# The third quarter of W: split where it lies and turned by DMA, and W's second half loaded ahead of tiles 4 and 5

**Trace summary.** One profiled execution on the slowest core, in us unless ns is written; L12 is line 12 of the kernel. 1 busy time (PEld: TensorE's weight loads), 2 busy tenths in 40 slices (PEclk: granted clock), 3 DMA queues, 4 the chain that ended last, 5 costly groups with the idle time before them and its releaser, 6 DMA issues.

```text
span 408.2 us, 6599 instructions
## 1 busy us (share of the span) xinstructions
PE 399.1 (98%) x1948; PEld 190.5 (47%) x1948; DVE 340.0 (83%) x510; ACT 335.2 (82%) x549; POOL 264.2 (65%) x396
## 2 busy tenths in 40 slices
PE   7999999999999999999999999999999999999994
PEld 7744444444444444444444444444444444444443
DVE  5998899998887878878888887887888888997765
ACT  4996877887787787787788799988798799998663
POOL 4685687687765666666676576576566667576353
PEclk9999999999999999999999999999999999999998
DMA  8959537849998979999898999998998999999845
GB/s 221 306 117 222 144 67 191 156 142 195 198 240 153 250 148 203 205 180 256 129 254 143 204 243 211 227 202 197 197 245 156 252 170 204 232 211 213 159 108 103
DMA packets 178484, 78.07 MB, mean 191 GB/s; under 512 B 105228, under 2 KB 169228, under 8 KB 178444
## 3 DMA queue, kind: packets, MB, share of 16 engines
q1 hardware_dynamic: 177068, 76.96, 90.7%
q10 hardware_dynamic: 1376, 0.66, 0.7%
HBM read 36.18 MB, written 16.78 MB: 130 GB/s over the span
## 4 chain that ended last, share of the span: by engine, by line
PE 91%; SPq 3%; DVE 3%; DMA 1%; issue 1%; ACT 0%; DVEq 0%
PE py L1110 14%; PE ph L1092 13%; PE ph L1098 13%; PE ph L1093 13%; PE pz L1098 13%; PE pz L1092 13%; PE pz L1093 13%; SPq L355 2%; DMA w_natural<-in_L_attn_Wh_dram 1%; SPq L351 1%; DVE stats L798 0%; DVE h_first L929 0%; DVE unscale L813 0%; DVE n_q L847 0%; SPq L419 0%
## 5 line engine op out<-in xcount | busy, mean ns | idle before, releaser
L548 POOL TENSOR_SCALAR a<-a 128x512 f32<-128x512 f32 x63 | 41.5, 659 | 87.0 <-ACT a L698 84.6
L1092 PE MATMUL ph<-x_hi,w_hi 128*128 128x512 f16 (+1 forms) x256 | 95.9, 376 | 0.8 <-DVE w_lo L842 0.8
L1092 PE MATMUL pz<-x_hi,w_hi 128*128 128x512 f16 (+1 forms) x256 | 95.9, 376 | 0.0
L1093 PE MATMUL pz<-x_hi,w_lo 128*128 128x512 f16 (+1 forms) x256 | 95.8, 376 | 0.0
L1093 PE MATMUL ph<-x_hi,w_lo 128*128 128x512 f16 (+1 forms) x256 | 95.8, 376 | 0.0
L543 POOL TENSOR_TENSOR out_sb<-out_sb,x_again 128x512 f32<-128x512 f32 x56 | 86.6, 1551 | 13.6 <-DMA x_again<-in_L_attn_x_dram 7.6
L693 ACT ACTIVATE z<-pz,cols,unscale 128x512 f32<-128x512 f32 x63 | 48.9, 775 | 48.2 <-PE pz L1098 48.2
L873 DVE TENSOR_TENSOR n_lo<-xn,n_hi 128x512 f16<-128x512 f32 x58 | 43.0, 742 | 33.4 <-ACT n_hi L625 33.3
L1098 PE MATMUL pz<-x_lo,w_hi 128*128 128x512 f16 (+1 forms) x264 | 66.0, 373 | 0.0
L1098 PE MATMUL ph<-x_lo,w_hi 128*128 128x512 f16 (+1 forms) x264 | 66.0, 373 | 0.0
L1110 PE MATMUL py<-x_q,kq 128*128 128x512 bf16 x256 | 64.1, 379 | 0.0
(11 more groups left out here) (107 smaller groups left out, 525.6 us busy)
## 6 DMA issues: line engine op xcount, KB each, us to landing
x_ring<-in_L_attn_x_dram SPq DMA_DIRECT2D x14, 1024.0 KB, 8.2
x_again<-in_L_attn_x_dram SPq DMA_DIRECT2D x56, 256.0 KB, 5.1
out_dram<-out_sb SPq DMA_DIRECT2D x56, 256.0 KB, 5.0
x_ring<-in_L_attn_x_dram SPq DMA_DIRECT2D x16, 256.0 KB, 4.9
out_dram<-x_ring SPq DMA_DIRECT2D x4, 256.0 KB, 4.1
w_natural<-in_L_attn_Wz_dram SPq DMA_DIRECT2D x4, 128.0 KB, 3.6
w_natural<-in_L_attn_Wh_dram SPq DMA_DIRECT2D x4, 128.0 KB, 4.0
kern<-in_L_ffn_kernel_dram SPq DMA_DIRECT2D x1, 512.0 KB, 7.1
```

Source lines behind the costliest of these rows:

```text
L1092: pe.matmul(dst, w_hi[:, w, kb, cut], x_hi[:, slot, tiles, kb], start=(kb == 0), stop=False)
L1093: pe.matmul(dst, w_lo[:, w, kb, cut], x_hi[:, slot, tiles, kb], start=False, stop=False)
```

**Timings so far.**

| | kernel before |
|---|---|
| device time, median of 3 runs | 410.03 us |
| the profiled execution | 410.04 us, span 408.2 us |
| TensorE matmuls busy | 399.1 us (98%) |
| VectorE (DVE) busy | 340.0 us (83%) |
| ScalarE (ACT) busy | 335.2 us (82%) |
| GpSimd (POOL) busy | 264.2 us (65%) |
| chain of waits that ended last | PE 91%, SP's queue 3%, DVE 3%, DMA 1% |
| from 10 to 20 us | PE 9.55, DVE 9.40, ACT 9.46, POOL 6.61 us busy |
| from 20 to 30 us | PE 9.21, DVE 9.80, ACT 9.90, POOL 8.19 us busy |
| from 30 to 40 us | PE 10.00, DVE 9.26, ACT 6.61, POOL 6.02 us busy |

**Computes.**

```python
def reference(x, Wz, bz, Wh, bh, kernel, s_in, s_k, bias):   # x (4, 2048, 512) f32; Wz, Wh (512, 512) f32
    xn = _layernorm(x, axis=-1)
    z = sigmoid(einsum('btd,ed->bte', xn, Wz) + bz)
    h_tilde = einsum('btd,ed->bte', xn, Wh) + bh
    log_a = log(1.0 - z + 1e-08)
    b = z * h_tilde
    h = _parallel_scan_affine(log_a, b)          # h_t = a_t * h_(t-1) + b_t, a = exp(log_a)
    x_q = (xn.astype(bf16).astype(f32) / s_in[0]).astype(float8_e4m3fn)
    k_q = (kernel.astype(f32) / s_k[0]).astype(float8_e4m3fn)
    y = dot(x_q.astype(f32), k_q.astype(f32)) * (s_in[0] * s_k[0])
    return x + h + (y.astype(bf16) + bias)
```

**Modification.** Quarter 2 of W takes the way of quarter 3. ACT writes its scaled high parts in the natural layout, DVE its low parts, both into the slot of n_q that group 0 needs later, and two transposing DMAs write w_hi and w_lo. Step 2 waits for both of them before its first matmul. POOL's two scalings of quarter 2, the splits from PSUM by ACT and DVE, and TensorE's two turns of quarter 2, are gone. The loads of quarters 2 and 3 of Wz and Wh are issued ahead of those of x's tiles 4 and 5. The lists of ACT and DVE are put in another order: the measuring (mean and variance) of tiles 4 and 5 comes after the splits of quarter 1, and ACT's gate of step 0 and high part of tile 4 come later.

```diff
--- before.py
+++ after.py
@@ -196,7 +196,7 @@
         w_turned = sem("w_turned")
         w_part_ready = sem("w_part_ready")
         w_low_part_ready = sem("w_low_part_ready")
-        w_part_turned = sem("w_part_turned")
+        w_part_turned = [sem(f"w_part{i}_turned") for i in range(2)]
         w_hi_ready = sem("w_hi_ready")
         w_lo_ready = sem("w_lo_ready")
         bias_row_ready = sem("bias_row_ready")
@@ -304,9 +304,9 @@
 
             return ph[:, 3] if (w, eb) == (1, 1) else py[:, w]
 
-        def w_part(low):
-
-            return n_q[:, 1, 2 * low:2 * low + 2].bitcast(F16)
+        def w_part(eb, low):
+
+            return n_q[:, eb - 2, 2 * low:2 * low + 2].bitcast(F16)
 
         def b_of(s, tiles=slice(0, TT)):
             return flat(ph[:, s % GATE_SLOTS, tiles])
@@ -366,11 +366,10 @@
                 sp.wait_ge(ready, count)
                 sp.dma_start_transpose(to[:, 1, tiles].rearrange("p t k c -> p (t k) c"), flat(of[:, 1, tiles])).then_inc(turned, 16)
 
-            def turn_w_part(low, ready):
-                eb = EB - 1
+            def turn_w_part(eb, low, ready):
                 to = (w_hi, w_lo)[low][:, :, :, eb * P:(eb + 1) * P].rearrange("p w k c -> p (w k) c")
-                sp.wait_ge(ready, 2)
-                sp.dma_start_transpose(to, flat(w_part(low))).then_inc(w_part_turned, 16)
+                sp.wait_ge(ready, 2 * (eb - 1))
+                sp.dma_start_transpose(to, flat(w_part(eb, low))).then_inc(w_part_turned[eb - 2], 16)
 
             def turn_hi(g):
                 i = g % 2
@@ -419,10 +418,10 @@
                 sp.dma_start(rows.rearrange("b (i e) -> b i e", i=QUADS),
                              line.rearrange("(i b e) -> b i e", i=QUADS, b=EB)).then_inc(rows_loaded, 16)
             load_w(1, 1, 2)
+            load_w(0, 2, EB)
+            load_w(1, 2, EB)
             load_tile(4)
             load_tile(5)
-            load_w(0, 2, EB)
-            load_w(1, 2, EB)
             load_tile(6)
             load_tile(7)
             load_group(2)
@@ -440,8 +439,9 @@
                     if s == STORE_STEP[g]:
                         store(g)
                 if s == 1:
-                    turn_w_part(0, w_part_ready)
-                    turn_w_part(1, w_low_part_ready)
+                    for eb in (2, 3):
+                        turn_w_part(eb, 0, w_part_ready)
+                        turn_w_part(eb, 1, w_low_part_ready)
                     turn_first(x_hi, n_hi, n_hi_ready, 2, 0, first_hi_turned)
                     turn_first(x_lo, n_lo, second_lo_ready, 2, 0, first_lo_turned)
                     turn_first(x_hi, n_hi, n_hi_ready, 4, 1, first_hi_turned)
@@ -567,8 +567,6 @@
             scales_of(4, 2)
             normalise(4)
             normalise(5)
-            scale_w(0, 2)
-            scale_w(1, 2)
             second_low_part(4)
             gate(0)
             scales_of(6, 2)
@@ -634,10 +632,9 @@
                 nc.scalar.activation(wnat[:, eb, w], wnat[:, eb, w], ACT.Copy,
                                      scale=row_inv[:, w, eb:eb + 1]).then_inc(w_scaled_by_act, 1)
 
-            def scale_and_split_w(w):
-                eb = EB - 1
+            def scale_and_split_w(w, eb):
                 act.wait_ge(row_inv_ready, eb + 2)
-                nc.scalar.activation(w_part(0)[:, w], wnat[:, eb, w], ACT.Copy,
+                nc.scalar.activation(w_part(eb, 0)[:, w], wnat[:, eb, w], ACT.Copy,
                                      scale=row_inv[:, w, eb:eb + 1]).then_inc(w_part_ready, 1)
 
             def to_bf(t):
@@ -660,8 +657,8 @@
             def cast_q(t):
                 g, i = t // TT, t % TT
                 act.wait_ge(n_f8_ready, t + 1)
-                if i == 0 and g == 1:
-                    act.wait_ge(w_part_turned, 2 * 16)
+                if i == 0 and g < 2:
+                    act.wait_ge(w_part_turned[g], 2 * 16)
                 elif i == 0 and g >= 2:
                     act.wait_ge(q_turned[g % 2], g // 2 * 16)
                 nc.scalar.activation(n_q[:, g % 2, i], n_f8[:, t % 2], ACT.Copy).then_inc(n_q_cast, 1)
@@ -734,19 +731,19 @@
             scale_w(1, 1)
             sum_rows(0, 2)
             split_w(0, 1)
+            sum_rows(1, 2)
             split_w(1, 1)
-            sum_rows(1, 2)
+            to_bf(3)
+            scale_and_split_w(0, 2)
+            scale_and_split_w(1, 2)
             sum_rows(0, 3)
             sum_rows(1, 3)
+            gate(0)
+            scale_and_split_w(0, 3)
+            scale_and_split_w(1, 3)
             high_part(4)
-            gate(0)
-            scale_and_split_w(0)
-            split_w(0, 2)
-            scale_and_split_w(1)
             gate(1)
-            to_bf(3)
             high_part(5)
-            split_w(1, 2)
             to_bf(4)
             high_part(6)
             to_bf(5)
@@ -841,11 +838,10 @@
                 dve.wait_ge(w_hi_ready, 2 * eb + w + 1)
                 v.tensor_tensor(w_lo[:, w, :, cut], w_bank(w, eb), w_hi[:, w, :, cut], ALU.subtract).then_inc(w_lo_ready, 1)
 
-            def scale_and_split_w_lo(w):
-                eb = EB - 1
-                dve.wait_ge(w_part_ready, w + 1)
-                v.scalar_tensor_tensor(w_part(1)[:, w], wnat[:, eb, w], row_inv[:, w, eb:eb + 1],
-                                       w_part(0)[:, w], ALU.mult, ALU.subtract).then_inc(w_low_part_ready, 1)
+            def scale_and_split_w_lo(w, eb):
+                dve.wait_ge(w_part_ready, 2 * (eb - 2) + w + 1)
+                v.scalar_tensor_tensor(w_part(eb, 1)[:, w], wnat[:, eb, w], row_inv[:, w, eb:eb + 1],
+                                       w_part(eb, 0)[:, w], ALU.mult, ALU.subtract).then_inc(w_low_part_ready, 1)
 
             def scale_bh(eb):
                 dve.wait_ge(row_inv_ready, eb + 2)
@@ -996,8 +992,6 @@
             first_low_part(1)
             split_w_lo(1, 0)
             scale_rows(1)
-            measure(4)
-            measure(5)
             dve.wait_ge(cols_turned, 1)
             v.tensor_copy(cols[:], ph[:, 3, 0, 0:3 * EB]).then_inc(cols_ready, 1)
             first_low_part(2)
@@ -1008,17 +1002,19 @@
             scale_bh(1)
             split_w_lo(0, 1)
             split_w_lo(1, 1)
+            measure(4)
             scale_rows(2)
+            measure(5)
+            scale_and_split_w_lo(0, 2)
+            scale_and_split_w_lo(1, 2)
+            scale_rows(3)
             measure(6)
-            scale_rows(3)
+            gate(0)
+            scale_and_split_w_lo(0, 3)
+            scale_and_split_w_lo(1, 3)
             measure(7)
-            gate(0)
-            scale_and_split_w_lo(0)
-            split_w_lo(0, 2)
             scan(0)
-            scale_and_split_w_lo(1)
             measure(8)
-            split_w_lo(1, 2)
             scale_bh(2)
             scale_bh(3)
             measure(9)
@@ -1068,7 +1064,7 @@
                 elif eb == 1:
                     pe.wait_ge(w_scaled_by_act, w + 1)
                 else:
-                    pe.wait_ge(w_scaled_by_pool, (1, 0, 2 + w)[eb])
+                    pe.wait_ge(w_scaled_by_pool, 1)
                 if eb == 1 and w == 1:
                     pe.wait_ge(cols_ready, 1)
                 elif eb >= 1:
@@ -1176,10 +1172,10 @@
             first_half(1, 1, 2).then_inc(ph_done, 1)
             for s in range(1, LAST):
                 g, eb = s // EB, s % EB
-                if s < EB - 1:
+                if s == 1:
                     pe.wait_ge(w_lo_ready, 2 * s + 1)
-                elif s == EB - 1:
-                    pe.wait_ge(w_part_turned, 2 * 16)
+                elif s < EB:
+                    pe.wait_ge(w_part_turned[s - 2], 2 * 16)
                 if s == EB:
                     pe.wait_ge(first_hi_turned, 2 * 16)
                 elif eb == 0:
@@ -1193,8 +1189,6 @@
                     pe.wait_ge(lo_turned[g % 2], g // 2 * 16)
                 project_lo(pz[:, s % 2], 0, eb, g % 2).then_inc(pz_done, 1)
                 if s == 1:
-                    turn_w(0, 2)
-                if s < EB - 1:
                     pe.wait_ge(w_lo_ready, 2 * s + 2)
                 if s == LAST - 1:
                     project_y(LAST)
@@ -1202,8 +1196,6 @@
                     pe.wait_ge(h_ready, s - GATE_SLOTS + 1)
                 project_hi(ph[:, s % GATE_SLOTS], 1, eb, g % 2)
                 project_lo(ph[:, s % GATE_SLOTS], 1, eb, g % 2).then_inc(ph_done, 1)
-                if s == 1:
-                    turn_w(1, 2)
                 for k in backs(s):
                     project_y(k)
             last_step(LAST)
```

**After the run.** The edit cost 0.53% of the run time.

| | kernel before | changed kernel |
|---|---|---|
| device time, median | 410.06 us (409.99 to 410.37, 4 runs) | 412.24 us (412.11 to 412.54, 4 runs) |
| ratio | | 1.0053, 95% interval 1.0042 to 1.0065 |
| the profiled execution | 410.04 us, span 408.2 us | 412.19 us, span 410.4 us |

A forecast was written before the change was run, and what follows sets the result against it. TensorE was taken to bound the kernel: 1.7 us saved would give 408.3 us, but idling 2.4 to 3.0 us makes step 3 0.5 to 1.1 us later, plus 0.3 us at step 4: 411.1 us, between 409.5 and 412.4.

The forecast's parts named there:

- What is saved: Steps 1 and 2: TensorE loses two turns of about 0.45 us each and a 0.79 us wait for w_lo, 1.7 us in all.
- When step 2 can begin: Start of step 2: quarter 2's second DMA lands at 26.2 to 26.8 us, so TensorE idles 2.4 to 3.0 us.
- that step 3 begins 0.5 to 1.1 us later: Start of step 3: at 31.4 to 32.0 instead of 30.91 us, from 2.4 to 3.0 us idle against 1.7 saved.
- The third part: Step 4: later measurements of tiles 4 and 5 make group 1's four DMAs land near when needed; 0.3 us added as estimate.
- The way to the other side: Step 2: row scales or DMAs come 2 us sooner, it waits only 0.5 us, time 408.8 us; chance of faster 0.14.
- the likeliest case: Whole kernel: slower, chance 0.58, against 0.28 for within 0.2% and 0.14 for faster.

**Why the prediction was right, and 1.1 us too low.**

Main cause: step 2's weights now come through two transposing DMAs that land 2.8 us after TensorE is done with step 1, and within that idling TensorE's granted clock falls: it is 0.51 for the first 2.9 us of step 2, which costs 1.4 us more. The change takes 1.9 us away at that place, and the stretch before it was 0.1 us shorter, so that 2.2 us are lost: 410.06 to 412.24 us (ratio 1.0053, interval 1.0042 to 1.0065). With the idling filled by 12 matmuls that nobody reads, the clock stayed at 1.00 and the profiled execution took 410.94 us instead of 412.19 (medians 411.14 and 412.24 us, though four of its ten executions took 411.86 to 414.17).

- **What is saved.** The prediction took 1.7 us for two turns and a pause. Measured by distances of starts it is 1.90 us. Right in kind. An idling of 2.4 to 3.0 us less 1.7 would be 0.7 to 1.3 us and not the 0.5 to 1.1 us that the prediction gave; it got these from the start of step 3, which holds the whole 1.9. The saving is worth nothing while step 2 waits for a DMA: with as many turns put back ahead of the wait the median was 410.95 us, no higher than the 412.26 us of the changed kernel on that chip. That it was lower is put down to the shorter idling, which the turns leave, and not shown by a trace.
- **When step 2 can begin.** Forecast: quarter 2's row scales at 20.2 us, high part to the queue at 21.6, low part's DMA issued at 23.0 and landed at 26.2 to 26.8 us, 2.4 to 3.0 us after step 1. Measured: 20.0, 21.4, 22.8 and 26.5 us, 2.79 us. Right, in the profiled execution. In two other executions, one of the changed kernel again and one with the turns put back, the landing took 4.9 and 5.2 us instead of 3.7, and the waits were 3.8 and 3.7 us. The prediction took 3.2 us from a w_lo that was issued 3.7 us after the last load before it had landed. In the seven traces of the changed kernel and its variants w_lo landed 2.8 to 3.4 us after the load of kern (the 8-bit product's weights), the last load before it in the queue. That kern holds it is argued from this and not isolated.
- **The step that failed: that step 3 begins 0.5 to 1.1 us later.** It took step 2 as 5.2 us long, at full clock, after an idling of up to 3 us. It was 6.6 us long: its first seven matmuls started some 0.4 us apart instead of 0.216, at a granted clock of 0.51. This missing term of 1.38 us is more than the whole error of 1.1 us. Step 3 began 2.19 us later.
- **The third part, 0.3 us at step 4,** because group 1's tiles are measured and split later and their four DMAs land near when step 4 wants them. Measured: 0. Step 4 was itself 2.2 us late, and x_hi, the high part of group 1's tiles, was there 1.0 us before it. The mechanism is real but hidden: the measurements of tiles 4 and 5 moved back by 5 us leave POOL idle for 7.2 us, and x_hi's second half lands at 37.3 us, after the 36.1 us at which step 4 began before the change. With step 2 fed by quarter 1's weights, so that it waited for nothing, step 3 began 1.1 us behind step 2, step 4 waited 2.4 us for x_hi, and the kernel took 411.98 us (1.0049, 1.0025 to 1.0074).
- **The way to the other side**, that the scales or DMAs come 2 us sooner and give 408.8 us, could not have come in while x_hi lands at 37.3 us: it lacked that second limit, 1.2 us behind the start of step 4 in the kernel before. With DVE's row scales of quarter 2 put ahead of tile 4's measurement and its low parts ahead of tile 5's, the wait at step 2 was 0.7 us shorter, and step 4 waited 0.48 us for x_hi (median 411.61 us). With the same order and 9 matmuls in the wait the two DMAs were issued 1.1 and 0.7 us sooner but took 5.4 and 5.2 us, and the later one landed 0.9 us later than in the changed kernel (median 411.44 us).
- **The time.** 411.1 us forecast, 412.24 measured, within the range of 409.5 to 412.4, and slower as the likeliest case had it. It is 0.2 us under the upper bound, and that is partly luck: the 0.3 us for step 4, which measured 0, hid a part of the missing clock term.

Still open: why kern's load lands at 23.7 us in one execution and 24.4 in another with the same issue time, and why the clock falls sooner in one idling than in another. In one trace of the changed kernel TensorE idled from 23.75 us and the granted clock was 0.72 from 25.5 to 26.5 us; in the other it idled from 23.89 us and the clock was 1.00 until 26.5 us and 0.65 from 26.5 to 27.0. An idling of 2.44 us at step 4, in the run whose step 2 took quarter 1's weights, passed without a fall.

**What to carry to other kernels.**

Work taken off the busiest engine is a gain only if what the engine needs next comes as early as the engine gets free; here 1.9 us were saved and paid back with 2.8 us of waiting, since a turn by DMA takes from issue to landing 3.2 us or more where TensorE's two turns of the quarter took 0.9 together. When a forecast has TensorE idle for two or three microseconds, add a term for the clock and read it from a trace with such a gap. When a transfer is urgent, look at which loads stand before it in its queue and when they land. And when measurements are put back to make room for something urgent, follow what hangs on them (here POOL's scales, the next group's splits and its DMAs) to the step that needs it.

**What the runs showed of the hardware that was not expected.**

- Filling a gap with matmuls of no use shortened the kernel: the profiled time with 12 of them was 1.25 us lower, at a granted clock of 1.00 instead of 0.51 in step 2's first 2.9 us.
- The granted clock fell while TensorE idled, before the next matmul, and the time lost to it differs between executions of one kernel: 1.38 us in one profile of the changed kernel, 2.78 us (7.96 - 5.18) in the other.
- A transposing DMA of one part of a quarter (256 KB) took 3.2, 3.7, 4.9 and 5.2 us from issue to landing in different traces; issued 1.1 us sooner, among loads still under way, w_hi's took 5.4 us instead of 3.6, and the pair landed no sooner.
- Quarter 2's w_lo landed 2.8 to 3.4 us after the load issued last before it in the queue in all seven traces, whatever its own issue time; with that issue time the same to 0.04 us in three of them, it landed at 26.5, 27.8 and 28.2 us.
